# Moving a small block of matmuls inside six of 32 slots of a recommendation tower

## The chip, the cores and the metric

The kernel runs on one core of a Trainium2 chip. The metric is the device time of one execution in microseconds (us). The median of three runs of the kernel before is 700.66 us (698.87 to 701.46). Engines are called as the profile calls them: PE is TensorE (PEld its weight loads), DVE VectorE, ACT ScalarE, POOL GpSimd, SP the queue that issues most transfers.

## The reference

For a batch of 2048 rows, 24 embedding tables give e of shape [2048, 24, 16]. Three layers of a compressed interaction network are applied, each with 64 outputs, and the outputs are summed over the 16 dimensions. The 192 sums and 16 dense values go through a small network of three layers.

```python
e = stack([tbl_f[ids[:, f]] for f in range(24)], axis=1)     # [2048, 24, 16]
Xk, outs = e, []
for W in (W0, W1, W2):                                       # (24*H_prev, 64) each
    Wr = W.reshape(24, H_prev, 64)
    Xk = einsum('bfd,bhd,fho->bod', e, Xk, Wr)               # x1, x2, x3
    outs.append(Xk.sum(axis=2))
h = concatenate(outs + [dense_ctx], axis=1)                  # [2048, 208]
h = maximum(h @ W_top1 + b_top1, 0)
h = maximum(h @ W_top2 + b_top2, 0)
y = h @ W_top3
```

## The kernel before

The batch is cut into 16 tiles of 128 rows, and each tile into two slots of 64 rows; a slot is 1024 columns (64 rows by 16 dimensions), kept as two halves of 512. In the program a slot is `slot(q)`, q from 0 to 31. All five engines have their own order of instructions, written out by hand, and wait for each other by semaphores; nothing is reordered by a planner. So an instruction that waits holds all that stands behind it on its engine.

In slot q, PE works on three stages of different slots at once:

- **Layer 2 of slot q.** There are 12 steps, `contract(q, s)` (line 878), s from 0 to 11. Each takes one product tile, x0 times x1, that DVE makes (`product`, line 651), and adds it up in the PSUM bank `acc[q % 2]`. Products come in three batches of four. A batch needs `spread_x0` (line 827), by which PE writes 8 fields of x0 into a PSUM ring of two buffers, `ring[0]` and `ring[1]`. In slot q the batch 4 to 7 uses `spread_x0(3q+1)`, the batch 8 to 11 uses `spread_x0(3q+2)`, and `spread_x0(3q+3)` is for the products 0 to 3 of slot q+1.
- **Layer 1 of slot p = q+2.** PE adds pairs of x0 into a ring buffer (`add_pairs`, line 841, or `add_third_pairs`, line 859), ACT squares them (`square`, line 349), and PE multiplies the squares with three tiles of weights (`layer1`, line 849). From p = 8 on, the third tile of weights is shared by two slots: an even p (a first slot of a tile) uses `add_third_pairs` and `layer1_thirds` (line 869), which serve p and p+1, and an odd p only reads what was put by. ACT copies x1 out of PSUM (`copy_x1`, line 362) and the other slot's part (`copy_third`, line 369).
- **Layer 3 of slot q-1.** Since only its sum over dimensions is wanted, x2 is turned (`copy_x2`, line 381, `turn_x2`, line 886, `copy_x2t`, line 388), and the sums over dimensions of x2 times x0 are taken by `gram_of(q-1)` (line 897): 32 small matmuls against a diagonal arrangement `diag` of x0, into the two PSUM banks `misc[0]` and `misc[1]`. ACT copies them out by `copy_gram(q-1, 0)` and `copy_gram(q-1, 1)` (line 403). Once in four slots (q % 4 == 0) `sum_group` (line 908) multiplies four slots' sums by the weights of layer 3.

The order on PE in a slot with q even and q >= 6, as the kernel before has it, is: contract 0 and 1; `spread_x0(3q+1)`; `add_pairs(p, 0)`; `turn_x2(q-1)`; contract 2 and 3; `layer1(p, 0)`; contract 4 and 5; `spread_x0(3q+2)`; `add_pairs(p, 1)`; **`gram_of(q-1)`**; contract 6 to 9; `spread_x0(3q+3)`; `add_third_pairs(p)`; contract 10; `layer1(p, 1)`; in slots with q % 4 == 0 `sum_group`; `layer1_thirds(p)`; contract 11. In the next slot contract 0 waits until ACT's `copy_x1(p)` is done (line 973), since both use one bank. `add_third_pairs` goes into the ring buffer out of which the products 8 to 11 of this slot are made, so it waits for all twelve (line 1058: `multiplied` up to `products_of(n + 2)`, which is 12q + 12).

The order on ACT in such a slot is: `copy_x2(q-1)`; `square(p, 0)`; `copy_x2t(q-1)`; from q = 10 on `split_hi` and `turn_emb` (lines 327 and 395, two copies of a later tile's embeddings); `square(p, 1)`; `copy_gram` 0 and 1; `square(p, 2)`; in slots 6 and 8 `split_hi` and `turn_emb` here; `copy_x1(p)`; `copy_third(p)`. Behind them come `copy_x2(q)` and the rest of the next slot.

SP loads the diagonal arrangement of slot q+1 once `gram_of(q-1)` has read its buffer (line 276), behind the loads of x1 for slot q+2.

Of the kernel before, what the change touches and what calls it, by code (L numbers as in the profile page):

```python
# [38 lines left out]
SLOTS = 2 * TILES  # L39
# [22 lines left out]
GP = 4  # L62
PAIRED = 8
# [10 lines left out]
def tower(nc, x):  # L74
    with ExitStack() as ctx:
# [99 lines left out]
        def x1_bank(p):  # L175

            return acc[1 if p == 1 else 0 if p == 2 else (p + 1) % 2]

        def squares_of(p, c):

            if p < PAIRED:
                return 3 * p + c + 1
            return 3 * PAIRED + 5 * ((p - PAIRED) // 2) + 3 * (p % 2) + c + 1
# [9 lines left out]
        def diags_of(q):  # L193

            return 16 * CB * (q // 2 + 1)
# [23 lines left out]
        def tile_turned_in(q):  # L219

            if q in (2, 4):
                return q // 2 + 1
            return (q + 3) // 2 if q % 2 == 1 and q >= 5 and (q + 3) // 2 < TILES else None

        def sums_of(q):

            return None if q == 0 or q + 2 >= SLOTS else "late" if q in (2, 4) else "plain"
# [90 lines left out]
        def _(act):  # L318
            copy = ACT.Copy

            def split_hi(t):

                act.wait_ge(gathered[t % 2], gathers_of(t))
                if t == 1:
                    act.wait_ge(small_done, 7)
                act.wait_ge(turned, t)
                nc.scalar.activation(parts[:, :, 0:F], emb[:, t % 2].rearrange("p f d -> p d f"), copy).then_inc(hi_done, 1)
# [14 lines left out]
            def square(p, c, b):  # L342

                act.wait_ge(sums_ready, squares_of(p, c))
                if c == 0 and p > 0:
                    act.wait_ge(x1_ready, p)
                height = 128 if c == 2 and p >= PAIRED else ONE
                sums = (pair if b is None else ring[b])[0:height]
                nc.scalar.activation(squares[0:height, c, :], sums.rearrange("p k c -> p (k c)"), ACT.Square)\  # L349
                    .then_inc(squared, 1)  # L350
# [13 lines left out]
            def copy_third(p, b):  # L364

                act.wait_ge(x1_ready, p + 1)
                if p > PAIRED:
                    act.wait_ge(x1_copied, p)
                nc.scalar.activation(third[:, :], ring[b][:, 0, :], copy).then_inc(third_copied, 1)
# [6 lines left out]
            def copy_x2(q):  # L376

                act.wait_ge(contracted, STEPS * (q + 1))
                if q >= 1:
                    act.wait_ge(x2t_ready, q)  # L380
                nc.scalar.activation(x2[:, :], acc[q % 2][:, :], copy).then_inc(x2_copied, 1)  # L381

            def copy_x2t(q):

                act.wait_ge(x2t_ready, q + 1)
                if q >= 1:
                    act.wait_ge(gram_ready, q)
                nc.scalar.activation(x2t[:, :, :, :].rearrange("p g k o -> p (g k o)"), misc[1][:, :], copy).then_inc(x2t_copied, 1)  # L388

            def turn_emb(t):  # L390

                act.wait_ge(gathered[t % 2], gathers_of(t))
                if t >= 2:
                    act.wait_ge(emb_t_stored[t % 2], stores_of(t - 2))
                nc.scalar.activation(emb_t[:, t % 2, :, :], emb[:, t % 2].rearrange("p f d -> p d f"), copy).then_inc(emb_t_done, 1)
# [40 lines left out]
            def hidden1(nb, half, b):  # L436

                for k in range(2):
                    m = 2 * half + k
                    act.wait_ge(mm1_ready, 4 * nb + m + 1)  # L440
                    if m == 0 and nb >= 1:
                        act.wait_ge(mm2_ready, 2 * nb)
                    nc.scalar.activation(h1[:, m, :], ring[b][:, k, :], ACT.Relu, bias=bt1[:, m:m + 1]).then_inc(h1_done, 1)
# [14 lines left out]

            def slot(q):
                t, sums, p, n = tile_turned_in(q), sums_of(q), q + 2, FGS * q  # L460
                nb = q // 8 - 1
                ahead = q // 2 + 2 if q % 2 == 0 and q >= 6 and q // 2 + 2 < TILES else None
                copy_x2(q - 1)
                if sums == "plain":
                    square(p, 0, n % 2)
                copy_x2t(q - 1)
                if t is not None and t <= 4:
                    split_hi(t)
                    turn_emb(t)
                if ahead is not None and q >= 10:  # L470
                    split_hi(ahead)
                    turn_emb(ahead)
                if q >= 9 and q % 8 == 1:
                    hidden1(nb, 0, n % 2)
                if q >= 9 and q % 8 == 3:
                    hidden2(nb, n % 2)
                if sums == "plain":
                    square(p, 1, (n + 1) % 2)
                if t is not None:
                    copy_turned(t)  # L480
                else:
                    copy_gram(q - 1, 0)
                    copy_gram(q - 1, 1)
                if q >= 9 and q % 8 == 1:
                    hidden1(nb, 1, (n + 1) % 2)
                if q >= 9 and q % 8 == 3:
                    copy_y(nb, (n + 1) % 2)
                if sums == "late":
                    square(p, 0, (n + 1) % 2)
                    square(p, 1, n % 2)  # L490
                    square(p, 2, n % 2)
                    copy_gram(q - 1, 0)
                    copy_gram(q - 1, 1)
                    copy_x1(p)
                elif t is not None and p < PAIRED:
                    square(p, 2, n % 2)
                    copy_gram(q - 1, 0)
                    copy_x1(p)
                    copy_gram(q - 1, 1)
                elif t is not None:  # L500
                    copy_gram(q - 1, 0)
                    copy_gram(q - 1, 1)
                elif sums == "plain" and (p < PAIRED or p % 2 == 0):
                    square(p, 2, n % 2)
                summed = q >= GP and q % GP == 0
                if summed:
                    copy_z2(q // GP - 1)
                if q >= 8 and q % 8 == 0:
                    copy_sum1(q // 8 - 1)
                if ahead is not None and q < 10:  # L510
                    split_hi(ahead)
                    turn_emb(ahead)
                if summed:
                    copy_out2(q // GP - 1)
                if sums == "plain" and p >= PAIRED and p % 2 == 0:
                    copy_x1(p)
                    copy_third(p, n % 2)
                elif t is None and sums == "plain" and p < PAIRED:
                    copy_x1(p)

# [90 lines left out]
            for q in range(2, SLOTS):  # L611
                slot(q)
# [192 lines left out]
        def _(pe):  # L805
# [56 lines left out]
            def layer1_thirds(p, b):  # L862

                pe.wait_ge(squared, squares_of(p, 2))
                for k in range(2):
                    for j in range(2):
                        rows = slice(64 * j, 64 * j + 64)
                        out = x1_bank(p) if j == 0 else ring[b][:, 0, :]
                        m = nc.tensor.matmul(out[H * k:H * k + H, :], w0_pair[rows, :], squares[rows, 2, k * BLK:(k + 1) * BLK],  # L869
                                             start=j == 1, stop=True)  # L870
                m.then_inc(x1_ready, 1)
# [17 lines left out]
            def gram_of(q):  # L889

                width = CB * GF
                pe.wait_ge(diag_in[q % 2], diags_of(q))
                for g in range(G):
                    for part in range(2):
                        rows = slice(64 * part, 64 * part + 64)
                        for k in range(2):
                            m = nc.tensor.matmul(misc[part][H * k:H * k + H, g * width:(g + 1) * width], x2t[rows, g, k, :],  # L897
                                                 diag[rows, q % 2, k * G + g, :, :], start=True, stop=True)
                m.then_inc(gram_ready, 1)
# [63 lines left out]
            def slot(q):  # L963
# [61 lines left out]
                    pe.wait_ge(out2_copied, 2 * (q // GP))  # L1025
                if t is not None:
                    turn(t)
                elif q >= 1:
                    gram_of(q - 1)
                contract(q, 6)  # L1030
                contract(q, 7)
# [41 lines left out]
                if t is None and q >= GP and q % GP == 0:  # L1073
                    pe.wait_ge(gram_copied, 2 * q)
                    sum_group(q // GP - 1)
                if first:
                    layer1_thirds(p, n % 2)
                elif late or plain and not second:
                    layer1(p, 2)
# [233 lines left out]
```

## Time and profile before

| | us |
|---|---|
| median of three runs | 700.66 |
| lowest and highest run | 698.87, 701.46 |
| the profiled execution's own time | 697.79 |
| its span in the trace | 696.0 |
| PE busy in the span | 675.3 |
| DVE busy | 522.8 |
| ACT busy | 304.5 |

The span is from the first to the last recorded instruction; 1.8 us of the execution's time lie around it. Busy matmuls overlap in the pipeline, so PE at 97% need not be PE at full rate: the starts of weight loads show better where PE's stream moves on and where it stands.

### The profile page before, as it was taken

The numbers are of one execution on the slowest core, as the hardware profiler recorded it, in microseconds if no ns is written. First come the engines' busy times: TensorE is split into PE (matmuls) and PEld (weight loads), VectorE is DVE, ScalarE is ACT, GpSimd is POOL, SyncE is SP. The second block draws the span as 40 slices with busy tenths as digits, with TensorE's granted clock in tenths as the row PEclk, the third lists the DMA queues.
The fourth block names the chain that finished last, engine by engine and source line by source line (L and its number), as shares of the span: only waits on it lengthen the run. The fifth ranks groups of instructions, "written<-read, shape, count | busy, mean of one in ns | idle before, by whom it ended". The sixth has DMA issues, their size and how long they took to land.

```text
span 696.0 us, 12133 instructions
## 1 busy us (share of the span) xinstructions
PE 675.3 (97%) x4780; PEld 276.3 (40%) x4780; DVE 522.8 (75%) x539; ACT 304.5 (44%) x528; POOL 355.1 (51%) x380
## 2 busy tenths in 40 slices
PE   6689999999999999999999999999999999999997
PEld 6523233343334333343334333343334333343355
DVE  7647787868897586779898677688988668497950
ACT  0264455455445443544445442444444543433143
POOL 6775777777777777717574754717575000000000
PEclk9889999999999999999999999999999999999999
DMA  9306577765775766538675775537676664546700
GB/s 143 48 8 130 110 146 151 139 124 90 147 148 106 135 130 127 100 67 153 127 146 118 134 144 101 98 80 141 137 149 129 127 130 78 93 105 126 134 3 1
DMA packets 94546, 78.32 MB, mean 113 GB/s; under 512 B 53091, under 2 KB 62521, under 8 KB 94473
## 3 DMA queue, kind: packets, MB, share of 16 engines
q1 hardware_dynamic: 81741, 74.02, 54.4%
q0 software_dynamic: 11968, 3.09, 4.2%
q8 instruction: 38, 0.62, 0.3%
q10 hardware_dynamic: 780, 0.43, 0.2%
q14 instruction: 19, 0.16, 0.1%
HBM read 9.32 MB, written 3.15 MB: 18 GB/s over the span
## 4 chain that ended last, share of the span: by engine, by line
PE 81%; DVE 9%; DMA 3%; SPq 3%; issue 1%; ACT 1%; DVEq 0%; ACTq 0%
PE acc L878 42%; PE acc L849 8%; DVE prod L651 6%; PE ring L827 5%; PE misc L897 4%; PE misc L908 3%; PE ring L926 3%; SPq L260 3%; PE ring L841 3%; DMA x1w<-x 2%; PE misc L886 2%; PE misc L818 2%; PE ring L917 2%; PE acc L869 2%; DVE x1w L712 1%; PE ring L918 1%
## 5 line engine op out<-in xcount | busy, mean ns | idle before, releaser
L651 DVE TENSOR_TENSOR prod<-ring,x1w 128x1024 f32<-128x1024 f32 x384 | 443.5, 1218 | 121.6 <-PE ring L827 100.4
L307 POOL DMA_INDIRECT emb<-in_table,idx x374 | 354.7, 948 | 179.6 <-issue 143.2
L878 PE MATMUL acc<-prod,w 128*64 128x512 f32 x1536 | 366.6, 602 | 0.6 <-DVE prod L651 0.2
L878 PEld LDWEIGHTS acc<-prod,w 128*64 128x64 f32 x1536 | 96.9, 136 | 190.6 <-issue 146.1
L349 ACT ACTIVATE squares<-ring 120x1024 f32<-120x1024 f32 (+1 forms) x75 | 76.8, 1025 | 174.1 <-PE ring L841 140.4
L849 PE MATMUL acc<-squares,w 120*64 120x512 f32 x288 | 76.1, 613 | 0.3 <-ACT squares L349 0.2
L403 ACT ACTIVATE gram<-misc 128x400 f32<-128x400 f32 x64 | 51.2, 904 | 38.1 <-PE misc L897 38.1
L336 ACT ACTIVATE x0p<-misc 48x256 fp32r<-48x256 f32 x120 | 45.3, 378 | 9.3 <-PE misc L818 7.0
L827 PEld LDWEIGHTS ring<-x0p,wide 48*128 48x128 f32 x192 | 17.9, 183 | 77.8 <-issue 63.0
L827 PE MATMUL ring<-x0p,wide 48*128 48x512 f32 x192 | 47.8, 495 | 0.1
L849 PEld LDWEIGHTS acc<-squares,w 120*64 120x64 f32 x288 | 20.4, 141 | 41.0 <-issue 37.6
L665 DVE TENSOR_REDUCE sum<-x 128x32 f32<-128x512 f32 x32 | 34.2, 1067 | 0.0
L841 PE MATMUL ring<-x0p,pair_sums 48*120 48x512 f32 x126 | 27.2, 429 | 3.3 <-DVE prod L651 1.4
L897 PE MATMUL misc<-diag,x2t 64*64 64x100 f32 x1024 | 29.4, 252 | 0.0
L381 ACT ACTIVATE x<-acc 128x512 f32<-128x512 f32 x32 | 19.3, 603 | 23.0 <-PE acc L878 22.8
L897 PEld LDWEIGHTS misc<-diag,x2t 64*64 64x64 f32 x1024 | 23.1, 132 | 10.4 <-issue 10.4
L674 DVE TENSOR_TENSOR z<-z,odd_sums 64x256 f32<-64x256 f32 x8 | 3.4, 422 | 29.7 <-ACT odd_sums L424 29.7
L908 PEld LDWEIGHTS misc<-gram,w 64*64 64x64 f32 x768 | 20.9, 133 | 6.0 <-issue 6.0
L388 ACT ACTIVATE x2t<-misc 128x512 f32<-128x512 f32 x32 | 19.0, 593 | 9.5 <-PE misc L886 9.5
L908 PE MATMUL misc<-gram,w 64*64 64x128 f32 x768 | 22.8, 271 | 0.0
L362 ACT ACTIVATE x<-acc 128x512 f32<-128x512 f32 x20 | 12.0, 598 | 22.6 <-PE acc L849 12.4
L926 PE MATMUL ring<-h,wt 128*128 128x512 f32 x48 | 21.4, 599 | 0.0
(115 smaller groups left out, 398.8 us busy)
## 6 DMA issues: line engine op xcount, KB each, us to landing
x1w<-x SPq DMA_DIRECT2D x248, 256.0 KB
emb<-in_table,idx POOLq DMA_INDIRECT x374
x_rows<-emb_t SPq DMA_DIRECT2D x16, 192.0 KB, 2.1
diag<-x_rows SPq DMA_DIRECT2D x128, 24.0 KB
w<-in_w SPq DMA_DIRECT2D x3, 384.0 KB
wt<-in_wt SPq DMA_DIRECT2D x1, 512.0 KB
wt1a<-in_wt SPq DMA_DIRECT2D x1, 256.0 KB
tables<-in_table ACTq DMA_DIRECT2D x3, 78.1 KB
```

Source lines behind the costliest of these rows:

```text
L307: nc.gpsimd.indirect_dma_start(out=emb[:, t % 2, f, :], out_offset=None, in_=x["tables"][f], in_offset=bass.IndirectOffsetOnAxis(ap=idx[:, ...
L336: last = nc.scalar.activation(cols.rearrange("p (g j e b) -> p e g j b", g=GC, e=2, b=CB)[:, odd], rows[:, r], copy)
L349: nc.scalar.activation(squares[0:height, c, :], sums.rearrange("p k c -> p (k c)"), ACT.Square)\
L403: nc.scalar.activation(gram[:, :, first:first + BB].rearrange("p f (g b r) -> p r g b f", r=2, b=CB)[:, part], misc[part][:, 0:G * CB * GF ...
L651: nc.vector.tensor_tensor(prod[:, (STEPS * q + s) % NZ, :], ring[n % 2].rearrange("p k c -> p (k c)"), x1w[:, q % 2, h, :], ALU.mult).then ...
L827: m = nc.tensor.matmul(ring[n % 2][:, k, :], wide[rows, f, :], x0p[rows, q // 2 % 2, q % 2, :], start=True, stop=True)
L841: m = nc.tensor.matmul(sums[0:ONE, k, :], pair_sums[rows, c, :], x0p[rows, p // 2 % 2, p % 2, :], start=True, stop=True)
L849: m = nc.tensor.matmul(x1_bank(p)[H * k:H * k + H, :], w0[:, c, :], squares[0:ONE, c, k * BLK:(k + 1) * BLK], start=c == 0, stop=c == last)
L878: m = nc.tensor.matmul(acc[q % 2][H * k:H * k + H, :], w1[:, h * FGS + f, :], z[:, k * BLK:(k + 1) * BLK], start=s == 0, stop=s == STEPS - 1)
L897: m = nc.tensor.matmul(misc[part][H * k:H * k + H, g * width:(g + 1) * width], x2t[rows, g, k, :], diag[rows, q % 2, k * G + g, :, :], sta ...
L908: m = nc.tensor.matmul(misc[k][H * odd:H * odd + H, 0:GP * BB], w2[rows, f, :], gram[rows, 1 + f, :], start=c == 0, stop=c == FC - 1)
L926: m = nc.tensor.matmul(ring[b][:, m_, :], wt2[:, k, m_ * 128:(m_ + 1) * 128], h1[:, k, :], start=k == 0, stop=k == 3)
```

## The change

A new predicate picks the slots with q % 4 == 2 for which p = q+2 lies in 8 to 31: q = 6, 10, 14, 18, 22 and 26. In these six slots `gram_of(q-1)` leaves its place ahead of contract 6 and stands directly ahead of `layer1_thirds(p)`. On ACT the two copies of its results leave their place ahead of `square(p, 2)`: the first stands behind `square(p, 2)`, the second behind `copy_third(p)`. The other 26 slots are as they were.

```diff
+        def gram_behind(q):
+            return q % GP == 2 and PAIRED <= q + 2 < SLOTS
...
@@ ACT, slot(q)
                 if t is not None:
                     copy_turned(t)
-                else:
+                elif not gram_behind(q):
                     copy_gram(q - 1, 0)
                     copy_gram(q - 1, 1)
...
                 elif sums == "plain" and (p < PAIRED or p % 2 == 0):
                     square(p, 2, n % 2)
+                    if gram_behind(q):
+                        copy_gram(q - 1, 0)
...
                 if sums == "plain" and p >= PAIRED and p % 2 == 0:
                     copy_x1(p)
                     copy_third(p, n % 2)
+                    if gram_behind(q):
+                        copy_gram(q - 1, 1)
@@ PE, slot(q)
                 if t is not None:
                     turn(t)
-                elif q >= 1:
+                elif q >= 1 and not gram_behind(q):
                     gram_of(q - 1)
                 contract(q, 6)
...
                 if first:
+                    if gram_behind(q):
+                        gram_of(q - 1)
                     layer1_thirds(p, n % 2)
```

## Rows read from the trace of the kernel before

**Rows 1.** Parts 1 and 4 of the profile's page.

```profile
PE 675.3 (97%) x4780; PEld 276.3 (40%) x4780; DVE 522.8 (75%) x539; ACT 304.5 (44%) x528; POOL 355.1 (51%) x380
...
PE 81%; DVE 9%; DMA 3%; SPq 3%; issue 1%; ACT 1%; DVEq 0%; ACTq 0%
```

**Rows 2.** Waits: who waited <- for whom, us, times, longest.

```profile
PEld acc L869 <- ACT squares L349: 4.9, 6, 0.8
```

**Rows 3.** Timeline, weight loads, slot 14: start, duration, what, count, idle before.

```profile
329.27 0.21 PEld L841 LDWEIGHTS ring<-x0p,pair_sums 48*120 48x120 f32 x2 [0.33 <-issue]
...
334.76 0.19 PEld L827 LDWEIGHTS ring<-x0p,wide 48*128 48x128 f32 x2 [0.81 <-issue]
...
335.42 0.72 PEld L897 LDWEIGHTS misc<-diag,x2t 64*64 64x64 f32 x32 [0.37 <-issue]
336.27 0.20 PEld L878 LDWEIGHTS acc<-prod,w 128*64 128x64 f32 x4
...
339.85 0.19 PEld L827 LDWEIGHTS ring<-x0p,wide 48*128 48x128 f32 x2 [0.81 <-issue]
340.04 0.34 PEld L859 LDWEIGHTS ring<-x0p,third_sums 48*128 48x128 f32 x4
340.75 0.20 PEld L878 LDWEIGHTS acc<-prod,w 128*64 128x64 f32 x4 [0.37 <-issue]
...
341.66 0.14 PEld L849 LDWEIGHTS acc<-squares,w 120*64 120x64 f32 x2 [0.28 <-issue]
342.62 0.13 PEld L869 LDWEIGHTS acc<-squares,w_pair 64*64 64x64 f32 x1 [0.81 <-ACT squares L349]
...
343.64 0.20 PEld L878 LDWEIGHTS acc<-prod,w 128*64 128x64 f32 x4 [0.81 <-DVE prod L651]
344.43 0.27 PEld L878 LDWEIGHTS acc<-prod,w 128*64 128x64 f32 x4 [0.59 <-ACT x L362]
346.37 0.19 PEld L827 LDWEIGHTS ring<-x0p,wide 48*128 48x128 f32 x2 [0.81 <-issue]
...
347.02 0.42 PEld L886 LDWEIGHTS misc<-ident,x 128*128 128x128 f32 x4 [0.36 <-issue]
```

**Rows 4.** Timeline, DVE, end of slot 13 and slot 14.

```profile
324.54 4.62 DVE L651 TENSOR_TENSOR prod<-ring,x1w 128x1024 f32<-128x1024 f32 x4 [1.03 <-PE ring L827]
...
335.37 4.62 DVE L651 TENSOR_TENSOR prod<-ring,x1w 128x1024 f32<-128x1024 f32 x4 [0.40 <-PE ring L827]
```

**Rows 5.** Timeline, ACT, slot 14.

```profile
336.45 1.59 ACT L403 ACTIVATE gram<-misc 128x400 f32<-128x400 f32 x2
340.86 1.03 ACT L349 ACTIVATE squares<-ring 128x1024 f32<-128x1024 f32 x1 [2.82 <-PE ring L859]
343.78 0.60 ACT L362 ACTIVATE x<-acc 128x512 f32<-128x512 f32 x1 [1.89 <-PE ring L869]
```

**Rows 6.** Timeline, weight loads, slot 16, around `sum_group`.

```profile
377.00 2.61 PEld L908 LDWEIGHTS misc<-gram,w 64*64 64x64 f32 x96 [0.81 <-issue]
379.57 0.14 PEld L869 LDWEIGHTS acc<-squares,w_pair 64*64 64x64 f32 x2
...
380.64 0.20 PEld L878 LDWEIGHTS acc<-prod,w 128*64 128x64 f32 x4 [0.81 <-issue]
```

**Rows 7.** Timeline, weight loads, slot 9: a `gram_of` with ACT idle.

```profile
244.40 0.72 PEld L897 LDWEIGHTS misc<-diag,x2t 64*64 64x64 f32 x32 [0.25 <-issue]
```

**Rows 8.** Timeline, ACT, slot 9: the copies of that `gram_of`.

```profile
245.39 1.60 ACT L403 ACTIVATE gram<-misc 128x400 f32<-128x400 f32 x2 [2.49 <-PE misc L897]
```

**Rows 9.** Timeline, weight loads, slot 6, first of `layer1_thirds`.

```profile
183.52 0.13 PEld L869 LDWEIGHTS acc<-squares,w_pair 64*64 64x64 f32 x1 [0.81 <-ACT squares L349]
```

**Rows 10.** Timeline, ACT, slot 6.

```profile
182.68 0.86 ACT L327 ACTIVATE parts<-emb 128x384 fp32r<-128x384 f32 x1
183.44 0.86 ACT L395 ACTIVATE emb_t<-emb 128x384 f32<-128x384 f32 x1
184.68 0.60 ACT L362 ACTIVATE x<-acc 128x512 f32<-128x512 f32 x1 [0.38 <-PE ring L869]
```

## The prediction

> **What bounds the kernel now.** I read the page first: PE is busy 97% of the span and holds 81% of the chain that ended last, DVE holds 9% [rows 1]. So a microsecond of PE's stream costs about a microsecond, unless PE stands waiting. Where it waits I read from the list of waits and then from the timeline of one changed slot, number 14, engine by engine.
>
> The list of waits holds a row that invites this change: six times the first weights of line 869 (`layer1_thirds`) come 0.8 us behind the load before them, put down to ACT's square [rows 2]. The timeline says otherwise. The square of slot 14 ends at 340.86 + 1.03 = 341.89 [rows 5], and the weights load at 342.62 [rows 3], 0.73 us after it. The same 0.81 us of idle stands ahead of line 827 with no wait at all [rows 3]. So it is a seam, the price of going from one shape of tiles to another, and not ACT.
>
> The second thing to see is how close DVE is. `spread_x0(3q+2)` loads weights at 334.76 and DVE starts the products 8 to 11 at 335.37, which end at 335.37 + 4.62 = 339.99 [rows 3, 4]. `add_third_pairs` (line 859) has to wait for the last of them, and its weights load at 340.04 [rows 3], 0.05 us after. It is not held up now: it comes 0.19 us behind the load of line 827 at 339.85, the duration of that load. But it has no slack either. From 334.76 to 340.04 DVE's way takes 5.28 us and PE's way takes 5.28 us.
>
> **Part 1, gram_of leaves the place ahead of contract 6.** On PE the block takes 336.27 - 335.42 = 0.85 us with its seams [rows 3]. Without it contract 6 to 9 and `spread_x0(3q+3)` come 0.85 us earlier, the latter at 339.00. The products don't: their start hangs on `spread_x0(3q+2)`, which is ahead of the removed block. So line 859 now waits for 339.99. What a held-up load looks like there is seen at the start of slot 14: the batch of rows 4 that began at 324.54 ends at 329.16, and line 841, which waits for it with 0.33 us of extra idle, loads at 329.27 [rows 3, 4], 0.11 us after. Line 859 so loads at 339.99 + 0.11 = 340.10 instead of 340.04, and the next contract at most 340.75 - 340.04 = 0.71 us later [rows 3], at 340.81 against 340.75. I take the gain as 0: all 0.85 us turn into PE waiting for DVE. Bounds: between a loss of 0.06 and a gain of 0.85 if for some reason the wait were not there. Contract 8 and 9 also come nearer their products; the load of contract 9 would be due near 335.42 + (339.85 - 336.27) - 0.85 - 0.5, about 337.6, and product 9 ends at 335.37 + 4.62/2 = 337.7. Loads run about 0.3 us ahead of need (the 0.28 us of idle between loads in rows 3), so that is covered, and if it weren't it would only eat from the wait at line 859.
>
> **Part 2, gram_of arrives ahead of layer1_thirds.** Its neighbour has the same 64*64 tiles, so no seam stands between them. The nearest row is `sum_group` in slot 16: its loads begin at 377.00, last 2.61 us, and line 869 loads at 379.57, 0.04 us before their end, with no idle; and line 869 to the next contract is 380.64 - 379.57 = 1.07 us there against 343.64 - 342.62 = 1.02 us in slot 14 [rows 3, 6]. So gram_of in its new place costs its own loads, 0.72 us [rows 3], less 0.04 plus 0.05: 0.73 us. Bounds: 2.61/3 us times 100/128 columns = 0.68 below, the whole block of 0.85 above. Nothing of it lies beside other work, since it stands in PE's own stream, and the wait of part 1 is ahead of it and can't take it in.
>
> A rule of the Trainium skill speaks for the change. In both places the rows show the load after a change of shape 0.95 to 0.96 us behind the one before (341.66 to 342.62), where it is about 0.43 within a run [rows 3]. "TensorEngine Tiling (Array Packing)", section Key Properties, says that changing the tiling mode drains the engine, and one such change per slot is saved here; the trace agrees. By that rule alone the sum would be 0.73 - 0.85 = -0.12 us a slot, a rival below; by the rows it is +0.73, because the saving falls in front of a wait.
>
> **Part 3, ACT's copies.** Call G the time of gram_of's first load in the new place. ACT starts to copy its result 245.39 - 244.40 = 0.99 us later [rows 7, 8]. A pair of these copies takes 1.59 us, one some 0.89, so the instruction behind a copy starts 0.70 us after it [rows 5]. `copy_x1` could start at G + 0.99 + 0.70 = G + 1.69. But x1 itself is ready only at G + 0.73 + (343.78 - 342.62) = G + 1.89 [rows 3, 5]. So the first copy is hidden behind `layer1_thirds`, with 0.20 us to spare. That matters: contract 0 of the next slot waits for `copy_x1` (0.59 us of idle at 344.43), and this wait is just covered now, as 343.64 to 346.37 is 2.73 us, six passes of 0.43 and a seam. Any lateness of `copy_x1` falls on the path whole. The second copy stands behind `copy_third`; behind it wait `copy_x2` and, on PE, `turn_x2`. Counting full durations, 0.60 each for the three copies of 128x512 and 0.89, `copy_x2` ends at G + 1.89 + 3 x 0.60 + 0.89 = G + 4.58; `turn_x2` is due at G + 0.73 + (347.02 - 342.62) = G + 5.13 [rows 3]. Hidden by 0.55 us. The next `square` is due later still.
>
> Slot 6 is different. There `split_hi` and `turn_emb` stand between `square(p, 2)` and `copy_x1`, and now the first gram copy stands ahead of them. Before, they ran while PE worked, and `copy_x1` started 184.68 - 183.52 = 1.16 us after the load of line 869 [rows 9, 10]. Now they run behind gram_of: G + 0.99 + 0.70, then 0.76 for each of the two (183.44 - 182.68) gives G + 3.21, where G takes the place of 183.52. That is 2.05 us later, and contract 0 of slot 7 comes that much later, instead of 0.73. This includes gram_of. Bounds: 0.73 if it were hidden, 2.4 with full durations of 0.89, 0.86 and 0.86.
>
> **SP and POOL.** The load of `diag` waits for gram_of, but stands behind the x1 loads of the same slot's end, which wait for `copy_x1`, later than gram_of in either order: 0. `turn_emb` and `split_hi` of slot 6 come some 3 us later, and gathers follow them; POOL is busy 51% [rows 1], so 0. DVE's next batch starts up to 0.5 us earlier, but PE doesn't wait for it in the odd slot.
>
> **Sum.** Five slots at 0.73 and slot 6 at 2.05: 3.65 + 2.05 = 5.7 us. The profiled execution would go from 697.79 to 703.5. It was 2.87 us below the median, so on medians I forecast 700.66 + 5.7 = 706.4 us, 0.8% slower. By the bounds of part 2 and of slot 6 the likeliest case spans 5 x 0.68 + 1.9 = 5.3 to 5 x 0.85 + 2.4 = 6.7, and the three runs of before lie 2.6 us apart, so its own range is 705 to 708.
>
> **Rivals.** (a) *The seam decides*: the wait at line 859 does not appear, as DVE would get its products done in time. Then each of five slots gains 0.12, and slot 6 pays 2.05 - 0.85 = 1.2: +0.6 us, 701.3; if `copy_x1` in slot 6 were on time too, 6 x -0.12 = -0.7 us, 699.9, not slower. For it: line 859 is not held up now and the rule above. Against it: the two ways of 5.28 us in rows 3 and 4. It decides from the point at which products end 0.85 us before PE needs them. (b) *Half given back*: PE's wait is there, but earlier products or freed ring buffers take some of it back in the odd slot: +3 us, 703.7. Against it: products follow `spread_x0`, which moves with PE. (c) *ACT becomes the bound*: the 0.20 us of slack ahead of `copy_x1` is not there, for instance if its start waits for the whole 0.89 us and more, 0.5 us late in five slots: +8.2 us, 708.9. For it: no slack at contract 0. Against it: G + 1.88 with the whole duration is still not later than G + 1.89. (d) A stall of 0.85 us lowers PE's clock: nothing in the rows shows that, I give it nothing of its own.
>
> **How the numbers follow.** Forecast 0.70, (a) 0.14, (b) 0.06, (c) 0.10. This kernel's measurement tells 0.5%, 3.5 us, from no change. Forecast and (c) are slower by more, with some of the forecast lost to spread of runs; (b) is split. Slower 0.82, same 0.15, faster 0.03, as no mechanism here gains 3.5 us. The range from 701.5 to 708.6 takes in the forecast, (b) and the edges of (a) and (c).
>
> **What would show it.** In the new trace, slot 14: line 859 loads about 1 us behind line 827 instead of 0.19, released by DVE, and 0.1 us behind the last product. Line 897 follows line 849 by 0.95, line 869 follows line 897 by about 0.7 without idle. `copy_x1` starts 1.16 us after line 869's load, except in slot 6, where contract 0 of slot 7 stands some 1.3 us. The distance from slot 14's to slot 15's `spread_x0` grows by 0.73. It would be wrong if line 859 were not held up, or `copy_x1` late everywhere.

## The result and the profile after

The changed kernel took 703.96 us (median of 6 runs, 703.61 to 707.98), against 699.73 us for the kernel before (6 runs, 698.02 to 701.46): 4.2 us more by the medians. The ratio estimated from all of the runs is 1.0096, with a 95% interval of 1.0064 to 1.0128: 6.7 us, 4.5 to 9.0. It is not the ratio of the medians, which is 1.0060, just below the interval: two of the six runs took 706.47 and 707.98 us, the other four 703.61 to 704.10. The forecast was 5.7 us more on a base of 700.66 us, 706.4 us, range 701.5 to 708.6.

First the page of the changed kernel: its span, part 1 and the shares of part 4 by engine.

```profile
span 701.9 us, 12133 instructions
...
PE 675.7 (96%) x4780; PEld 275.7 (39%) x4780; DVE 522.3 (74%) x539; ACT 304.6 (43%) x528; POOL 354.6 (51%) x380
...
PE 77%; DVE 14%; DMA 3%; SPq 2%; issue 2%; ACT 2%; DVEq 0%; ACTq 0%
```

PE does the same work, 675.7 us against 675.3 [rows 1], in a span that is 5.9 us longer. DVE's share of the chain that ended last grew from 9% to 14%, by some 35 us, far more than was lost: a batch of products that PE now waits for enters the chain with its whole 4.6 us, and six of them are 28 us. So the chain says where to look, and the timeline how much it is. The changed kernel's chain has such a batch in slot 14, from 338.80 on for 4.63 us; in the kernel before it has none there.

Slot 14 again, weight loads of the changed kernel. Lines from 222 on are 4 to 10 higher than before: 835 is `spread_x0`, 849 `add_pairs`, 867 `add_third_pairs`, 905 `gram_of`, 877 `layer1_thirds`, 886 `contract`, 894 `turn_x2`.

```profile
338.19 0.19 PEld L835 LDWEIGHTS ring<-x0p,wide 48*128 48x128 f32 x2 [0.81 <-issue]
...
338.85 0.20 PEld L886 LDWEIGHTS acc<-prod,w 128*64 128x64 f32 x4 [0.37 <-issue]
...
341.21 0.41 PEld L886 LDWEIGHTS acc<-prod,w 128*64 128x64 f32 x4 [0.44 <-DVE prod L659]
342.43 0.19 PEld L835 LDWEIGHTS ring<-x0p,wide 48*128 48x128 f32 x2 [0.81 <-issue]
343.47 0.30 PEld L867 LDWEIGHTS ring<-x0p,third_sums 48*128 48x128 f32 x4 [0.85 <-DVE prod L659]
344.13 0.20 PEld L886 LDWEIGHTS acc<-prod,w 128*64 128x64 f32 x4 [0.37 <-issue]
...
346.00 0.72 PEld L905 LDWEIGHTS misc<-diag,x2t 64*64 64x64 f32 x32 [0.81 <-issue]
346.66 0.14 PEld L877 LDWEIGHTS acc<-squares,w_pair 64*64 64x64 f32 x2
...
347.71 0.20 PEld L886 LDWEIGHTS acc<-prod,w 128*64 128x64 f32 x4 [0.81 <-issue]
348.50 0.27 PEld L886 LDWEIGHTS acc<-prod,w 128*64 128x64 f32 x4 [0.59 <-ACT x L366]
...
351.09 0.42 PEld L894 LDWEIGHTS misc<-ident,x 128*128 128x128 f32 x4 [0.37 <-issue]
```

Against [rows 3]: the load of `add_third_pairs` comes 1.04 us behind that of `spread_x0` instead of 0.19, with 0.85 us of idle that DVE ends. The removed block was 0.85 us. From the second `spread_x0` to contract 10 it takes 344.13 - 338.19 = 5.94 us; before it took 340.75 - 334.76 = 5.99. From `gram_of` to contract 11 it takes 347.71 - 346.00 = 1.71 us, where `layer1_thirds` alone took 1.02: 0.69 more. The slot grows by 0.69 - 0.05 = 0.64 us. Contract 9, at 341.21, is a little late for its product, and that eats only from the wait that follows.

DVE and ACT in the same slot:

```profile
338.80 9.14 DVE L659 TENSOR_TENSOR prod<-ring,x1w 128x1024 f32<-128x1024 f32 x8 [0.40 <-PE ring L835]
```

```profile
346.99 0.88 ACT L407 ACTIVATE gram<-misc 128x400 f32<-128x400 f32 x1 [1.72 <-PE misc L905]
347.85 0.60 ACT L366 ACTIVATE x<-acc 128x512 f32<-128x512 f32 x1
348.34 0.59 ACT L373 ACTIVATE third<-ring 128x512 f32<-128x512 f32 x1
348.82 0.87 ACT L407 ACTIVATE gram<-misc 128x400 f32<-128x400 f32 x1
```

DVE starts 0.61 us behind `spread_x0`, as before [rows 3, 4], and then makes eight products in one go, where a gap stood after the fourth: `spread_x0(3q+3)` is early enough now. Nobody gains by it. `copy_x1` starts at 347.85, 1.19 us behind the load of `layer1_thirds` against 1.16 in [rows 3, 5]: the first gram copy hides as counted.

Slot 6, ACT and then the load of contract 0 of slot 7:

```profile
185.41 0.89 ACT L407 ACTIVATE gram<-misc 128x400 f32<-128x400 f32 x1 [1.72 <-PE misc L905]
186.09 0.83 ACT L331 ACTIVATE parts<-emb 128x384 fp32r<-128x384 f32 x1
186.81 0.86 ACT L399 ACTIVATE emb_t<-emb 128x384 f32<-128x384 f32 x1
187.54 0.60 ACT L366 ACTIVATE x<-acc 128x512 f32<-128x512 f32 x1
```

```profile
184.43 0.72 PEld L905 LDWEIGHTS misc<-diag,x2t 64*64 64x64 f32 x32 [0.81 <-issue]
...
188.20 0.20 PEld L886 LDWEIGHTS acc<-prod,w 128*64 128x64 f32 x4 [1.86 <-ACT x L366]
```

`copy_x1` starts 3.11 us behind `gram_of`'s first load instead of 1.85 as in slot 14, and PE stands for it.

**A way to compare without the noise.** The kernel's time differs by some us between runs of one program: 23 runs of the kernel before, timed with experiments 1 to 4, took 694.78 to 701.10 us. The ten traces show where they differ. The first `turn_x2`, which belongs to slot 1 and is ahead of everything that differs, loads at 78.22 us in the trace before, at 79.07 in that of the changed kernel, and between 75.20 and 80.31 in the experiments below. That spread is the start of the kernel, and it is as large as what is to be measured. The granted clock goes with it: its mean over the first 80 us is 0.96 in the five traces with a first load at 75.20 to 77.63 us, and 0.87 to 0.91 in the five with one at 78.22 to 80.31; from 80 to 690 us it is 1.00 in all but that of experiment 5. The 23 runs divide in the same way, 694.78 to 697.28 us in the 5 with a mean clock of 0.995 over the whole run and 697.79 to 701.10 in the 18 with 0.985 to 0.990. Whether the clock makes the start longer or the other way round is not shown. In slots 1 to 4 the distances still differ from those of the trace before, by up to 0.66 us. From slot 5 on, outside the slots that an edit touches, the distances between the `turn_x2` loads of successive slots repeat to 0.02 us. So I read each change from how the distance of two such loads differs from the trace before: slot q's growth is taken from its `turn_x2` to the next slot's. Over the six slots the changed kernel grew by

| slot | 6 | 10 | 14 | 18 | 22 | 26 | sum | all others from slot 5 on |
|---|---|---|---|---|---|---|---|---|
| growth, us | 1.85 | 0.65 | 0.64 | 0.63 | 0.65 | 0.64 | 5.06 | within 0.02 each |

The rest of the span's 5.9 us is the 0.95 us by which this execution was behind at slot 6's `turn_x2`, ahead of anything that the change touches, less 0.07 us in the other slots together.

### The profile page after: what moved, and what is told of

Read it like the earlier page. It is cut to its first block, busy times and chain, and to the rows that moved or that the text cites. A ratio compares the mean times of both kernels' runs of the same rounds, so it can differ in the third digit from the quotient of the medians.

```text
span 701.9 us, 12133 instructions
## 1 busy us (share of the span) xinstructions
PE 675.7 (96%) x4780; PEld 275.7 (39%) x4780; DVE 522.3 (74%) x539; ACT 304.6 (43%) x528; POOL 354.6 (51%) x380
## 4 chain that ended last, share of the span: by engine, by line
PE 77%; DVE 14%; DMA 3%; SPq 2%; issue 2%; ACT 2%; DVEq 0%; ACTq 0%
PE acc L886 39%; DVE prod L659 10%; PE acc L857 8%; PE ring L835 5%; PE misc L905 4%; PE misc L916 3%; PE ring L934 3%; DMA x1w<-x 2%; SPq L264 2%; PE ring L849 2%; PE misc L894 2%; PE misc L826 2%; PE ring L925 2%; DVE x1w L720 1%; PE ring L926 1%
## 5 line engine op out<-in xcount | busy, mean ns | idle before, releaser
L385 ACT ACTIVATE x<-acc 128x512 f32<-128x512 f32 x32 | 19.6, 613 | 22.7 <-PE acc L886 22.6
L894 PE MATMUL misc<-ident,x 128*128 128x128 f32 x128 | 20.9, 286 | 0.1
```

## The experiments

Theory T: the removed block turned into an equal wait for DVE's last product at `add_third_pairs`; the block costs PE its 0.7 us in the new place; ACT hides its copies except in slot 6. Rivals: the new place itself is slow (PE or ACT), the wait has another source, or the saved change of tile shape does not exist. "Growth" below is against the trace before, by `turn_x2` loads.

**1. Fill the place that was left (e1_refill).**

```diff
@@ PE, behind contract 7
-                if second or plain and t is not None:
+                if second or plain and t is not None or gram_behind(q):
                     layer1(p, 1)
@@ PE, behind contract 10
-                if late or plain and t is None and not second:
+                if late or plain and t is None and not second and not gram_behind(q):
                     layer1(p, 1)
```

> The changed kernel with layer1(p, 1) moved from behind contract 10 to behind contract 7 in the six slots, so that 0.86 us of PE's work stands in the place that gram_of left. Theory (the removed 0.85 us only turned into a wait for DVE's last product at add_third_pairs): the wait goes back to under 0.1 us, gram_of alone covers the square ahead of layer1_thirds, and each slot becomes 0.82 us shorter than in the changed kernel: 4.9 us in all, which is 0.2 us slower than the kernel before (ACT's lateness in slot 6 of 1.2 us stays). Rival (the loss is in the new place itself, PE or ACT being slower there): nothing is won by a move ahead of it, and it stays 5 us slower than before.

Measured: 699.17 us, ratio 0.9999 (0.9982 to 1.0017) against the kernel before. Growth -0.15 or -0.16 us in each of slots 10 to 26, +1.05 in slot 6; +0.3 in all. Weight loads of slot 14:

```profile
337.96 0.19 PEld L835 LDWEIGHTS ring<-x0p,wide 48*128 48x128 f32 x2 [0.81 <-issue]
338.12 0.36 PEld L867 LDWEIGHTS ring<-x0p,third_sums 48*128 48x128 f32 x4
338.85 0.20 PEld L886 LDWEIGHTS acc<-prod,w 128*64 128x64 f32 x4 [0.36 <-issue]
339.86 0.72 PEld L905 LDWEIGHTS misc<-diag,x2t 64*64 64x64 f32 x32 [0.81 <-issue]
340.52 0.14 PEld L877 LDWEIGHTS acc<-squares,w_pair 64*64 64x64 f32 x2
```

The wait at line 867 is gone, and `gram_of` and `layer1_thirds` cost what they did. 0.8 us came back per slot with a move of other work into the old place and nothing changed in the new. T holds, the rival of the slow place falls, and 0.15 us is left under the time before: the block costs 0.69 us in the new place, where it cost 0.85 in the old one. That this is the change of tile shape that is saved fits, but was not tried apart.

**2. Slot 6's ACT order (e2_six).**

```diff
                     square(p, 2, n % 2)
                     if gram_behind(q):
+                        if ahead is not None and q < 10:
+                            split_hi(ahead)
+                            turn_emb(ahead)
                         copy_gram(q - 1, 0)
...
-                if ahead is not None and q < 10:
+                if ahead is not None and q < 10 and not gram_behind(q):
                     split_hi(ahead)
                     turn_emb(ahead)
```

> The changed kernel with ACT's split_hi and turn_emb of slot 6 ahead of the first copy_gram instead of behind it. Theory (slot 6 loses 1.2 us more than the other five because copy_x1 stands behind both): slot 6 grows by 0.65 us like the others, the whole 1.2 us faster than the changed kernel and 3.9 us slower than the one before. Rival (slot 6 is longer because DVE or the load of x1 is late): no change against the changed kernel, 5.1 us slower than before.

Measured: 704.17 us, ratio 1.0068 (1.0046 to 1.0091). Growth 0.65 in slot 6, as in the five others (0.63 to 0.66), 3.9 us over the slots from 6 on. The timing can't tell it from the changed kernel, the trace can: slot 6 grew by 1.85 there. ACT in slot 6:

```profile
184.20 1.02 ACT L353 ACTIVATE squares<-ring 128x1024 f32<-128x1024 f32 x1 [4.26 <-PE ring L870]
185.12 0.86 ACT L331 ACTIVATE parts<-emb 128x384 fp32r<-128x384 f32 x1
185.88 0.86 ACT L399 ACTIVATE emb_t<-emb 128x384 f32<-128x384 f32 x1
186.94 0.88 ACT L407 ACTIVATE gram<-misc 128x400 f32<-128x400 f32 x1 [0.20 <-PE misc L908]
187.80 0.60 ACT L366 ACTIVATE x<-acc 128x512 f32<-128x512 f32 x1
```

The two embedding copies fit in the time until `gram_of` is done, with 0.20 us of idle left. The whole extra 1.2 us of slot 6 was their place in the order.

**3. Both (e3_refill_six).** The two diffs above together.

> Both edits together: layer1(p, 1) behind contract 7, and slot 6's two embedding copies ahead of copy_gram. Theory: 6.1 us faster than the changed kernel, and as one change of tile shape per slot is saved, 6 x 0.17 = 1.0 us faster than the kernel before. Rival (the change of shape is not saved, or is paid elsewhere): 0 against before.

Measured: 698.65 us, ratio 0.9995 (0.9974 to 1.0016): no difference in time. Growth -0.14 to -0.16 in slots 10 to 26, and +0.18 in slot 6, -0.6 us in all from slot 6 on, not the 1.0 expected. With the refill `gram_of` comes 0.86 us earlier behind the square, so the two embedding copies that fitted in experiment 2 are late: the first gram copy starts 1.55 us behind `gram_of`'s load there and contract 0 waits a little. Direction as T has it, the size of slot 6 was missed.

**4. gram_of in both places (e4_twice).**

```diff
-                elif q >= 1 and not gram_behind(q):
-                    gram_of(q - 1)
+                elif q >= 1:
+                    gram_of(q - 1, gram_behind(q))
```

> The changed kernel with gram_of also in its old place in the six slots, so its 32 matmuls run twice; the second time they write the same values. Theory (taking the block out of the old place won nothing, as DVE's products end at the same time): no slower than the changed kernel, 5.1 to 5.3 us slower than before. Rival (the removal did win something, and the new place costs more than 0.65 us): slower than the changed kernel by up to 6 x 0.85 = 5.1 us, 10 us slower than before.

Measured: 704.25 us, ratio 1.0086 (1.0062 to 1.0109), within the spread of the changed kernel's 703.96. Growth 0.68 or 0.69 us in slots 10 to 26, 1.90 in slot 6: 0.03 to 0.05 us a slot more than the changed kernel. Slot 14:

```profile
335.58 0.72 PEld L905 LDWEIGHTS misc<-diag,x2t 64*64 64x64 f32 x32 [0.37 <-issue]
...
340.01 0.19 PEld L835 LDWEIGHTS ring<-x0p,wide 48*128 48x128 f32 x2 [0.81 <-issue]
340.20 0.34 PEld L867 LDWEIGHTS ring<-x0p,third_sums 48*128 48x128 f32 x4
```

In `gram_of` the second argument leaves out the semaphore. This is the plainest of the runs: 0.85 us of matmuls put back into each of six slots cost about 0.04 us each. So taking them out had won about that.

**5. ACT's order as it was (e5_act_before).** Only PE's part of the change, ACT copies both results ahead of `square(p, 2)`.

```diff
-                elif not gram_behind(q):
+                else:
                     copy_gram(q - 1, 0)
                     copy_gram(q - 1, 1)
...
-                    if gram_behind(q):
-                        copy_gram(q - 1, 0)
...
-                    if gram_behind(q):
-                        copy_gram(q - 1, 1)
```

> The changed kernel with ACT's order as it was before the change: both copies of gram_of's result stand ahead of square(p, 2). Theory (only the split order lets ACT's copies hide): line layer1_thirds now waits for two copies and the square behind gram_of, 0.99 + 1.40 + 1.03 us after its first load instead of 0.66, which makes each of the six slots 2.8 us longer than in the changed kernel, 3.4 us longer than before, 20 us in all. Rival (ACT has enough idle time, its order does not matter): as the changed kernel, 5 us slower than before.

Measured: 726.16 us in one run. Growth 3.38 and 3.40 in slots 18 and 26, as expected, but 4.91, 5.10, 5.10 and 5.06 in slots 6, 10, 14 and 22; 27 us in all where 20 were expected. So ACT's split order is worth some 22 us in this one run's trace; moving the matmuls without it would have cost five times as much. The other 7 us are of another kind. The stall at `layer1_thirds` (line 873) is the same in slot 14 and in slot 18:

```profile
357.41 0.13 PEld L873 LDWEIGHTS acc<-squares,w_pair 64*64 64x64 f32 x1 [2.71 <-ACT squares L353]
...
358.43 0.20 PEld L882 LDWEIGHTS acc<-prod,w 128*64 128x64 f32 x4 [0.81 <-issue]
359.21 0.19 PEld L882 LDWEIGHTS acc<-prod,w 128*64 128x64 f32 x2 [0.59 <-ACT x L366]
359.86 0.24 PEld L882 LDWEIGHTS acc<-prod,w 128*64 128x64 f32 x2 [0.46 <-issue]
360.72 0.24 PEld L882 LDWEIGHTS acc<-prod,w 128*64 128x64 f32 x2 [0.61 <-issue]
...
441.71 0.13 PEld L873 LDWEIGHTS acc<-squares,w_pair 64*64 64x64 f32 x1 [2.71 <-ACT squares L353]
...
442.73 0.20 PEld L882 LDWEIGHTS acc<-prod,w 128*64 128x64 f32 x4 [0.81 <-issue]
443.51 0.27 PEld L882 LDWEIGHTS acc<-prod,w 128*64 128x64 f32 x4 [0.59 <-ACT x L366]
```

In slot 14 the loads then come 0.86 us apart (359.86 to 360.72) where they are 0.43 apart otherwise: PE runs at half speed for some 3.5 us. Busy time by stretch, with the granted clock in the column before the last two (PE, PEld, DVE, ACT and POOL busy, PEclk, DMA share, GB/s), shows it:

```profile
357.00:362.00 5.00, 4.59 (x18) 1.32 (x20) 0.00 (x0) 2.04 (x4) 3.71 (x4) 0.68 0.31 38
...
440.00:445.00 5.00, 3.29 (x20) 0.96 (x20) 0.92 (x2) 3.24 (x6) 2.71 (x3) 1.00 0.08 10
```

A mean of 0.68 in a stretch is a mixture of the two levels, 2.4 and 1.2 GHz; from 358.8 to 362.2 us alone it is 0.50, the lower one. In slot 18 it stays at 1.00.

**6. gram_of inside the wait (e6_in_wait).** Between `spread_x0(n+3)` and the wait of `add_third_pairs`; ACT as in the changed kernel.

```diff
                 if first:
+                    if gram_behind(q):
+                        gram_of(q - 1)
                     pe.wait_ge(multiplied, products_of(n + 2))
                     add_third_pairs(p, n % 2)
...
-                    if gram_behind(q):
-                        gram_of(q - 1)
                     layer1_thirds(p, n % 2)
```

> The changed kernel with gram_of between spread_x0(n+3) and the wait of add_third_pairs, so that its matmuls run while DVE finishes, instead of directly ahead of layer1_thirds. Theory (PE stood 0.85 us there for nothing): gram_of is hidden in the wait but for about 0.3 us of changes of tile shape, since it now stands alone between two blocks of another shape; 0.3 us a slot longer than before, 2 us in all, and 3 us faster than the changed kernel. Rival (the wait is not one for DVE, any block costs its full length wherever it stands): 5 us slower than before.

Measured: 700.39 us, ratio 1.0030 (1.0005 to 1.0055). Growth 0.28 in slot 6 and 0.20 to 0.22 in slots 10 to 26, 1.3 us in all. The result is a third below the expected 0.3 a slot and 2 us, its direction was right: of the block's 0.85 us 0.6 are hidden in the wait. Weight loads of slot 14 show where the rest is:

```profile
341.61 0.19 PEld L835 LDWEIGHTS ring<-x0p,wide 48*128 48x128 f32 x2 [0.81 <-issue]
342.04 0.72 PEld L905 LDWEIGHTS misc<-diag,x2t 64*64 64x64 f32 x32 [0.25 <-issue]
342.89 0.30 PEld L867 LDWEIGHTS ring<-x0p,third_sums 48*128 48x128 f32 x4
```

`gram_of` loads 0.43 us behind `spread_x0`, where `add_third_pairs`, which has the same tile shape as `spread_x0`, stood 0.19 behind it before: 0.24 us. The block itself takes 0.85 us, as in its old place. So the growth is this 0.24, less the 0.05 us between `add_third_pairs` and contract 10 that the changed kernel saves too.

**7. Shorter products (e7_half).** Half of each of the products 8 to 11 is left out.

```diff
+                cols = slice(0, COLS // 2 if s >= 8 and gram_behind(q) else COLS)
-                nc.vector.tensor_tensor(prod[:, (STEPS * q + s) % NZ, :], ...)
+                nc.vector.tensor_tensor(prod[:, (STEPS * q + s) % NZ, cols], ...[:, cols],
+                                        x1w[:, q % 2, h, cols], ALU.mult)
```

> The changed kernel with the products 8 to 11 of the six slots made over the first 512 of their 1024 columns only, which leaves a part of layer 2 uncomputed: DVE's batch ends some 2 us earlier and nothing else is moved. Theory (DVE's last product is what add_third_pairs waits for): its load follows that of spread_x0 by 0.19 us again instead of 1.03, and the slots 10 to 26 become 0.15 us shorter than before, as in the run that put layer1(p, 1) there; slot 6 stays about 1 us longer. Rival (another engine or a semaphore holds line add_third_pairs): its load stays 1.03 us behind and the slots stay 0.65 us longer than before.

Measured: 696.55 us in one run. Growth -0.15 or -0.16 in slots 10 to 26, 1.05 in slot 6, the same as in experiment 1. Slot 14, weight loads and then DVE:

```profile
338.42 0.19 PEld L836 LDWEIGHTS ring<-x0p,wide 48*128 48x128 f32 x2 [0.81 <-issue]
338.53 0.43 PEld L868 LDWEIGHTS ring<-x0p,third_sums 48*128 48x128 f32 x4
```

```profile
334.79 2.48 DVE L660 TENSOR_TENSOR prod<-ring,x1w 128x512 f32<-128x512 f32 x4 [0.40 <-PE ring L836]
```

With the four products taking 2.48 us instead of 4.62, and no instruction moved on PE, the wait is gone: line 868 loads 0.11 us behind line 836, not the 0.19 expected. The wait was one for DVE's last product.

**8. A faster kernel (e8_outlast).** The refill of experiment 1, slot 6 left as in the kernel before, and in slots 8 to 28 with q % 4 == 0 `copy_out2` behind `copy_x1` and `copy_third`.

```diff
-            return q % GP == 2 and PAIRED <= q + 2 < SLOTS
+            return q % GP == 2 and PAIRED < q + 2 < SLOTS
@@ ACT, slot(q)
-                if summed:
+                if summed and not (sums == "plain" and p >= PAIRED):
                     copy_out2(q // GP - 1)
                 if sums == "plain" and p >= PAIRED and p % 2 == 0:
                     copy_x1(p)
                     copy_third(p, n % 2)
                     if gram_behind(q):
                         copy_gram(q - 1, 1)
+                    if summed:
+                        copy_out2(q // GP - 1)
```

> A try at a faster kernel: gram_of behind layer1(p, 1) only in slots 10 to 26, layer1(p, 1) behind contract 7 there, slot 6 as before; and in slots 8 to 28 with q % 4 == 0 ACT's copy_x1 and copy_third stand ahead of copy_out2. Theory: 5 x 0.15 us from one change of tile shape less, and 6 x 0.23 us as contract 0 of the next slot no longer waits for a copy_x1 that stands behind four small copies: 2.1 us, 0.3%, faster than before. Rival (copy_out2 that much later holds turn_x2 of the next slot): the 0.23 us come back there and 0.7 us are left, nothing to measure.

Measured: 696.8 us (12 runs) against 698.64, ratio 0.9960 (0.9936 to 0.9984): 1.1 to 4.5 us faster than the kernel before. Growth -0.15 to -0.17 in slots 10, 14, 18, 22 and 26, and -0.22 to -0.24 in slots 8, 12, 16, 20, 24 and 28; 2.2 us in all, against 2.1 expected. In the trace before, the loads around contract 0 of slot 13 were these:

```profile
309.03 0.20 PEld L878 LDWEIGHTS acc<-prod,w 128*64 128x64 f32 x4 [0.81 <-issue]
310.11 0.20 PEld L878 LDWEIGHTS acc<-prod,w 128*64 128x64 f32 x4 [0.88 <-ACT x L362]
```

and in this kernel:

```profile
307.25 0.20 PEld L888 LDWEIGHTS acc<-prod,w 128*64 128x64 f32 x4 [0.81 <-issue]
308.03 0.27 PEld L888 LDWEIGHTS acc<-prod,w 128*64 128x64 f32 x4 [0.59 <-ACT x L366]
```

1.08 us between them became 0.78, and of these 0.30 us 0.23 show as time won. `turn_x2` did not come late, so the rival falls.

## Why the prediction was right, point by point

- **What bounds.** The reading of the 0.8 us ahead of `layer1_thirds` as a seam and not a wait for ACT was right: it stands unchanged ahead of `gram_of` in the new place, where the trace names nothing that is waited for (0.81, 346.00), and with `gram_of` ahead of it `layer1_thirds` has none.
- **Part 1, gain of 0.** Right in mechanism, off by a little. The wait is 0.85 us. The products 8 to 11 end at 338.80 + 4.62 = 343.42 and the load comes 0.05 us behind it, not the 0.11 taken from line 841, so `add_third_pairs` stands 5.28 us behind `spread_x0(3q+2)` as before, with no loss. Contract 10 then loads 0.66 us behind it instead of 0.71, a gain of 0.05 us a slot where none was counted. The load of contract 9 was taken as covered and was not (0.44 us of idle at 341.21), which cost nothing, as the prediction allowed. Experiments 1, 4 and 7 show the mechanism from three sides: other work in the gap, the same work in the gap, and no gap.
- **Part 2, 0.73 us.** Measured 0.69. The term was over-sized by a little: `layer1_thirds` loads 0.66 us behind `gram_of`, not 0.68, and contract 11 loads 1.05 us behind that, not 1.07. With part 1 a slot grew by 0.64, not 0.73. Once the wait is gone the new place turns out cheaper than the old one, by 0.15 us in experiments 1 and 7, where 0.12 was worked out. That agrees with the rule of the Trainium skill, "TensorEngine Tiling (Array Packing)", section Key Properties, that a change of tiling mode drains the engine. One reading in the prediction was wrong but carried nothing: the 0.95 us between loads is not there in both places. In the old place `gram_of` loads 0.66 us behind `spread_x0` with 0.37 us of idle, and contract 6 behind `gram_of` has no idle listed [rows 3]. So a change of shape does not have one price.
- **Part 3, ACT.** Hidden in the five slots as counted. Slot 6 measured 1.85 us against 2.05: the three distances from the start of one copy to the next were 0.02 to 0.04 us shorter than the rows used for them had shown (0.68, 0.72, 0.73), and the 0.05 of part 1 comes off here as well. The rest is that behind the stall the next `spread_x0` loads 1.86 us after contract 0, where it was 1.94 before.
- **SP, POOL and DVE's early start: 0.** No other slot from slot 6 on grew by more than 0.02 us.
- **The sum.** 5.06 us in the trace against 5.7. By the timing 4.2 us between the medians, and 4.5 to 9.0 by the ratio. The forecast was 0.6 us too high in its terms and 2.4 us above the median. Of the 1.8 us between these, 0.9 are the base, 700.66 by three runs and 699.73 by six, and 0.8 are that the medians lie 4.2 us apart where the trace has 5.06: both are within the spread of runs. The forecast had taken 2.87 us for the distance of the profiled run to the median, which is that same spread and no property of the kernel.
- **The rivals.** (a), the seam decides, fell, but describes what happens once something else fills the place (experiment 1 with +0.3 us in all; +0.6 was worked out for it). (b) fell: nothing was given back in the odd slots, which grew by at most 0.02 us. (c) fell in the changed kernel; experiment 5 shows what it looks like when ACT's copies are not hidden. (d), that the stall of 0.85 us lowers PE's clock, was rightly given nothing: from 80 to 690 us the granted clock was 1.00 in both traces, and the means over the span, 0.988 and 0.990, differ by the start. It is real for a longer stall, below.

## What to carry to other kernels

Before a block is taken out of the bounding engine's stream, compare both ways to the next wait behind it: its own, and that of the engine it hands work to. Here both were 5.28 us, so the block was free filling where it stood. It cost 0.64 us a slot in its new place and 0.21 inside the wait (experiment 6); moved together with work of the same length that fills the gap, it won 0.15 us. A group of waits in the profile that names an engine need not be a wait: look up when that engine was done, and whether the same idle stands ahead of instructions that wait for nothing. And where runs differ by more than the change, distances inside the trace that repeat to 0.02 us tell what three medians can't.

## What the runs showed of the hardware

- A stall of PE can cost more than itself. In experiment 5 PE stood for 2.5 us in each of six slots behind `gram_of` (2.71 us between loads), after a shorter wait a few us before. In four of them the granted clock then fell to the lower level for 3.5 us or so, and these slots grew by 4.9 to 5.1 us instead of 3.4. In two of them, with the same stall to 0.02 us, it stayed up. What tells the two kinds apart was not tried. The waits of 0.85 us in the changed kernel left no such mark: its slots 10 to 26 grew by the same 0.63 to 0.65 us.
- The 32 small matmuls of `gram_of` cost 0.69 us beside `layer1_thirds`, which has their tile shape, and 0.85 us between two blocks of other shapes (experiments 1 and 7 show the 0.15 as time). Put between two blocks that share a shape they cost 0.24 us on top of the 0.85 (experiment 6).
- A weight load may come some 0.3 us late without any loss. Contract 0 loads 0.79 us after contract 11 in slot 14, where it is 0.48 within a run (336.27 to 336.75 in the kernel before). Nothing is lost: contract 11 to the next `spread_x0` takes 2.73 us [rows 3], and contract 6 to it, one contract more, 3.58, which is 0.85 or two steps of 0.43 longer. At 1.08 us 0.23 are lost (experiment 8).
